# State-space stage of a language-model kernel: the two pairs of a round half a round apart

### What is the reference?

```python
h = h + _L1_attn_ref(_layernorm(h, axis=-1), ...)

def _L1_attn_ref(x, Lambda_re, Lambda_im, B_re, B_im, C_re, C_im, log_step):
    step = STEP_SCALE * jnp.exp(log_step)
    Lam = -jnp.abs(Lambda_re) + 1j * Lambda_im
    Lam_bar = jnp.exp(Lam * step)
    gamma = (Lam_bar - 1.0) / Lam
    Bc = (B_re + 1j * B_im) * gamma[:, None]
    Bu = jnp.einsum('blh,ph->blp', x, Bc.real) + 1j * jnp.einsum('blh,ph->blp', x, Bc.imag)
    A_el = jnp.broadcast_to(Lam_bar, Bu.shape)
    ...
    _, states = jax.lax.associative_scan(binop, (A_el, Bu), axis=1)
    y = jnp.einsum('blp,hp->blh', states.real, C_re) - jnp.einsum('blp,hp->blh', states.imag, C_im)
    return jax.nn.relu(y) + x
```

### Which lines change?

The work of each stream is cut into functions and put in a new order, by half rounds. In each half, pair b is scanned, pair t, whose scans were in the half before, is finished (outputs, relu, sum), and pair a, to be scanned in the next half, is centred, normed and multiplied by the input matrices. The first and last halves stand outside the loop. The outputs go to bank 2 in place of bank 0 and count on a semaphore of their own. The residual is loaded a second time into a tile of its own, and the load of the input waits only for the centring that reads the tile. No arithmetic operation is added or left out. Of the removed lines, whose old form stands above, only the first and last of a run are shown.

```diff
--- before.py
+++ after.py
@@ -1793,7 +1793,7 @@
     VS = ["norm"] + [f"{x}{q}" for q in range(2) for x in ("cos_part", "sin_part", "rotated", "states")] + ["relu", "out"]
     SSN = ["square", "log", "rstd"]
-    TS = ["center", "var", "bu0", "bu1", "y"]
+    TS = ["center", "var", "bu0", "bu1"]
     GS = [f"{x}{q}" for q in range(2) for x in ("back_cos", "back_sin")]
     with ExitStack() as ctx:
         def one(name, shape, dt=F32):
@@ -1810,13 +1810,15 @@
         w = one("small", [P, 24])
         bmat, bt = one("bmat", [P, 4, D]), one("bt", [P, 2, 2, P])
         c1, c2 = one("c1", [P, D]), one("c2", [P, D])
+        resid = sb("resid", [P, T])
         h, sq, xn = sb("h", [P, T]), sb("sq", [P, T]), sb("xn", [P, T])
         za, zb = sb("za", [P, T]), sb("zb", [P, T])
         y = sb("y", [P, 2, T])
         u1, u2 = sb("u1", [P, 2, T]), sb("u2", [P, 2, T])
         ho = sb("ho", [P, T])
         ps = [[ctx.enter_context(nc.psum_tensor(f"ssm_ps{s}{k}", [P, T], F32)) for k in range(4)] for s in STREAMS]
-        h_in, stored = ([sem(f"{n}{s}") for s in STREAMS] for n in ("h_in", "stored"))
+        h_in, res_in, stored = ([sem(f"{n}{s}") for s in STREAMS] for n in ("h_in", "residual_in", "stored"))
+        TY = [Steps(sem(f"tensor_outputs{s}"), ["y"]) for s in STREAMS]
         V = [Steps(sem(f"vector_steps{s}"), VS) for s in STREAMS]
         S = [Steps(sem(f"scalar_steps{s}"), SSN) for s in STREAMS]
         TE = [Steps(sem(f"tensor_steps{s}"), TS) for s in STREAMS]
@@ -1832,16 +1834,51 @@
         marks = {}
+        def halves(eng, half):
+
+            half((0, 0), None, None)
+            half((1, 0), (0, 0), None)
+            with eng.Fori(0, N - 1) as j:
+                half((0, j + 1), (1, j), (0, j))
+                half((1, j + 1), (0, j + 1), (1, j))
+            half(None, (1, N - 1), (0, N - 1))
+            half(None, None, (1, N - 1))
+
         @block.sync
         def _(sp):
             sp.dma_start(params[:, :], dram["params_ssm"]).then_inc(params_loaded, 16)
-            with sp.Fori(0, N) as i:
...
-                    sp.dma_start(dram["h3"][bass.ds(i * 2 + s, 1), :, :].rearrange("a p t -> (a p) t"), ho[s][:, :]).then_inc(stored[s], 16)
+
+            def load(s, i):
+                wait_before(sp, TE[s], i, "center")
+                sp.dma_start(h[s][:, :], dram["h2"][bass.ds(i * 2 + s, 1), :, :].rearrange("a p t -> (a p) t")).then_inc(h_in[s], 16)
+
+            def load_residual(s, i):
+                wait_before(sp, V[s], i, "out")
+                sp.dma_start(resid[s][:, :], dram["h2"][bass.ds(i * 2 + s, 1), :, :].rearrange("a p t -> (a p) t")).then_inc(res_in[s], 16)
+
+            def store(s, i):
+                wait_now(sp, V[s], i, "out")
+                sp.dma_start(dram["h3"][bass.ds(i * 2 + s, 1), :, :].rearrange("a p t -> (a p) t"), ho[s][:, :]).then_inc(stored[s], 16)
+
+            load(0, 0)
+            load(1, 0)
+            load_residual(0, 0)
+            load(0, 1)
+            load_residual(1, 0)
+            with sp.Fori(0, N - 2) as j:
+                load(1, j + 1)
+                store(0, j)
+                load_residual(0, j + 1)
+                load(0, j + 2)
+                store(1, j)
+                load_residual(1, j + 1)
+            load(1, N - 1)
+            store(0, N - 2)
+            load_residual(0, N - 1)
+            store(1, N - 2)
+            load_residual(1, N - 1)
+            store(0, N - 1)
+            store(1, N - 1)
             for s in STREAMS:
                 sp.wait_ge(stored[s], 16 * N)
@@ -1934,44 +1971,61 @@
             then(nc.vector.memset(decay[:, :], 1.0))
             ts(decay[:, :], decay[:, :], c(R), None, ALU.mult, ALU.bypass)
             marks["total"] = count[0]
-            with dve.Fori(0, N) as i:
...
-                    nc.vector.tensor_tensor(ho[s][:, :], ho[s][:, :], h[s][:, :], ALU.add).then_inc(V[s].mark("out"), 1)
+
+            def normed(s, i):
+                wait_now(dve, S[s], i, "rstd")
+                nc.vector.tensor_tensor(xn[s][:, :], ps[s][0][:, :], sq[s][:, :], ALU.mult).then_inc(V[s].mark("norm"), 1)
+
+            def scanned(s, i, q):
+                wait_now(dve, TE[s], i, f"bu{q}")
+                wait_now(dve, V[s], i, "states0") if q else wait_before(dve, V[s], i, "states1")
+                nc.vector.tensor_tensor(za[s][:, :], ps[s][2 * q][:, :], cos[:, :], ALU.mult).then_inc(V[s].mark(f"cos_part{q}"), 1)
+                nc.vector.tensor_tensor(zb[s][:, :], ps[s][2 * q + 1][:, :], sin[:, :], ALU.mult).then_inc(V[s].mark(f"sin_part{q}"), 1)
+                wait_now(dve, V[s], i, f"sin_part{q}")
+                nc.vector.tensor_tensor(zb[s][:, :], za[s][:, :], zb[s][:, :], ALU.add).then_inc(V[s].mark(f"rotated{q}"), 1)
+                wait_now(dve, V[s], i, f"rotated{q}")
+                wait_before(dve, G[s], i, f"back_sin{q}")
+                nc.vector.tensor_tensor_scan(y[s][:, q, :], decay[:, :], zb[s][:, :], 0.0, ALU.mult, ALU.add
+                                             ).then_inc(V[s].mark(f"states{q}"), 1)
+
+            def finished(s, i):
+                wait_now(dve, TY[s], i, "y")
+                dve.wait_ge(stored[s], i * 16)
+                nc.vector.scalar_tensor_tensor(ho[s][:, :], ps[s][2][:, :], 0.0, xn[s][:, :], ALU.max, ALU.add).then_inc(V[s].mark("relu"), 1)
+                wait_now(dve, V[s], i, "relu")
+                wait_load(dve, res_in[s], i)
+                nc.vector.tensor_tensor(ho[s][:, :], ho[s][:, :], resid[s][:, :], ALU.add).then_inc(V[s].mark("out"), 1)
+
+            def half(a, b, t):
+                if b is not None:
+                    scanned(*b, 0)
+                if t is not None:
+                    finished(*t)
+                if a is not None:
+                    normed(*a)
+                if b is not None:
+                    scanned(*b, 1)
+
+            halves(dve, half)
         @block.gpsimd
         def _(pool):
             for s in STREAMS:
                 nc.gpsimd.sem_inc(G[s].sem, len(GS))
             pool.wait_ge(setup_v, marks["total"])
-            with pool.Fori(0, N) as i:
...
-                        nc.gpsimd.tensor_tensor(u2[s][:, q, :], y[s][:, q, :], sin[:, :], ALU.mult).then_inc(G[s].mark(f"back_sin{q}"), 1)
+
+            def turned_back(s, i, q):
+                wait_now(pool, V[s], i, f"states{q}")
+                wait_before(pool, TY[s], i, "y")
+                nc.gpsimd.tensor_tensor(u1[s][:, q, :], y[s][:, q, :], cos[:, :], ALU.mult).then_inc(G[s].mark(f"back_cos{q}"), 1)
+                nc.gpsimd.tensor_tensor(u2[s][:, q, :], y[s][:, q, :], sin[:, :], ALU.mult).then_inc(G[s].mark(f"back_sin{q}"), 1)
+
+            def half(a, b, t):
+                if b is not None:
+                    turned_back(*b, 0)
+                    turned_back(*b, 1)
+
+            halves(pool, half)
         @block.scalar
         def _(act):
@@ -1984,44 +2038,64 @@
             nc.scalar.activation(c(SI), c(TS_), ACT.Sin).then_inc(setup_s, 1)
             nc.scalar.activation(c(CO), c(TC), ACT.Sin).then_inc(setup_s, 1)
             nc.scalar.preload_act_table_set("natural_log_exp_and_others")
-            with act.Fori(0, N) as i:
...
-                    nc.scalar.activation(sq[s][:, :], sq[s][:, :], ACT.Exp, scale=-0.5).then_inc(S[s].mark("rstd"), 1)
+
+            def root(s, i):
+                wait_now(act, TE[s], i, "center")
+                nc.scalar.activation(sq[s][:, :], ps[s][0][:, :], ACT.Square).then_inc(S[s].mark("square"), 1)
+                wait_now(act, TE[s], i, "var")
+                nc.scalar.activation(sq[s][:, :], ps[s][1][:, :], ACT.Ln, bias=par("eps")).then_inc(S[s].mark("log"), 1)
+                wait_now(act, S[s], i, "log")
+                nc.scalar.activation(sq[s][:, :], sq[s][:, :], ACT.Exp, scale=-0.5).then_inc(S[s].mark("rstd"), 1)
+
+            def half(a, b, t):
+                if a is not None:
+                    root(*a)
+
+            halves(act, half)
         @block.tensor
         def _(pe):
             for s in STREAMS:
                 nc.tensor.sem_inc(TE[s].sem, len(TS))
+                nc.tensor.sem_inc(TY[s].sem, 1)
             pe.wait_ge(params_loaded, 16)
             pe.wait_ge(setup_v, marks["bmat"])
             nc.tensor.transpose(ps[0][0][:, 0:P], bmat[:, 2:4, :].rearrange("p a d -> p (a d)"), par("ident")).then_inc(setup_pe, 1)
             pe.wait_ge(setup_v, marks["total"])
-            with pe.Fori(0, N) as i:
...
-                    nc.tensor.matmul(ps[s][1][:, :], par("avg2"), sq[s][:, :], start=True, stop=True).then_inc(TE[s].mark("var"), 1)
+
+            def center(s, i):
+                wait_load(pe, h_in[s], i)
+                wait_before(pe, V[s], i, "sin_part0")
+                nc.tensor.matmul(ps[s][0][:, :], par("cen2"), h[s][:, :], start=True, stop=True).then_inc(TE[s].mark("center"), 1)
+                wait_now(pe, S[s], i, "square")
```

(33 more changed lines are left out.)

### Where does the old version spend its time?

The page is one execution under the profiler, slowest core; times in us unless marked ns, Lnnn a source line. Parts: engine busy times, 40 slices in busy tenths (PEclk is TensorE's granted clock), DMA queues, the critical chain, the costliest instruction groups (busy, mean ns, idle before and its releaser), DMA issues. The chain is left out here.

```text
span 6443.2 us, 87658 instructions
## 1 busy us (share of the span) xinstructions
PE 5460.9 (85%) x26599; PEld 3224.7 (50%) x26599; DVE 3212.4 (50%) x4804; ACT 3121.5 (48%) x4629; POOL 2385.8 (37%) x1678
## 2 busy tenths in 40 slices
PE   3656563699999999999999999989744899979999
PEld 1222232577777777777777777733211333333333
DVE  4555513355555555555555555522343344446666
ACT  1333321466666666666666666646401344434443
POOL 6777500454455455455445445400032122210000
PEclk8777776899999999999999999989877899989999
DMA  1111122111111111111111111011001100000000
GB/s 43 34 36 33 25 103 85 56 51 47 49 47 48 48 47 53 46 47 54 47 48 50 47 49 47 28 34 36 27 26 55 40 20 20 18 35 20 18 16 15
DMA packets 200729, 265.54 MB, mean 41 GB/s; under 512 B 79776, under 2 KB 84256, under 8 KB 199872
## 3 DMA queue, kind: packets, MB, share of 16 engines
q1 hardware_dynamic: 181600, 243.32, 12.5%
q0 software_dynamic: 18688, 17.07, 1.4%
HBM read 202.53 MB, written 57.74 MB: 40 GB/s over the span
## 5 line engine op out<-in xcount | busy, mean ns | idle before, releaser
L1486 PE MATMUL attn_logits<-attn_psi_high,attn_fq_high 128*128 128x512 f32 (+1 forms) x3072 | 1323.0, 431 | 69.3 <-POOL attn_psi_low L1201 56.5
L1201 POOL TENSOR_TENSOR attn_psi_low<-attn_psi,attn_psi_high 128x1536 fp32r<-128x1536 f32 x256 | 894.3, 3494 | 1231.9 <-ACT attn_psi_high L1278 1231.9
L1380 DVE TENSOR_REDUCE attn_nmax<-attn_logits 128x1 f32<-128x512 f32 x1024 | 705.4, 689 | 1286.5 <-PE attn_logits L1486 1278.4
L1486 PE MATMUL attn_logits<-attn_psi_high,attn_fq_low 128*128 128x512 f32 (+1 forms) x3072 | 1211.1, 394 | 0.0
L1486 PE MATMUL attn_logits<-attn_psi_low,attn_fq_high 128*128 128x512 f32 (+1 forms) x3072 | 1210.5, 394 | 0.0
L1288 ACT ACTIVATE attn_prob<-attn_logits,attn_nmax 128x512 f32<-128x512 f32 x1024 | 702.0, 686 | 824.6 <-DVE attn_nmax L1380 823.8
L1366 DVE SCALAR_TENSOR_TENSOR attn_psi<-attn_fk,attn_coef_c,attn_psi 128x512 f32<-128x512 f32 (+1 forms) x768 | 699.6, 938 | 100.2 <-POOL attn_fk L1181 51.8
L1486 PEld LDWEIGHTS attn_logits<-attn_psi_high,attn_fq_high 128*128 128x128 f32 (+1 forms) x3072 | 578.4, 188 | 332.5 <-issue 123.2
L1486 PEld LDWEIGHTS attn_logits<-attn_psi_high,attn_fq_low 128*128 128x128 f32 (+1 forms) x3072 | 576.9, 188 | 134.9
L1486 PEld LDWEIGHTS attn_logits<-attn_psi_low,attn_fq_high 128*128 128x128 f32 (+1 forms) x3072 | 583.6, 190 | 106.4 <-issue 15.1
L1437 PE MATMUL attn_turning<-sb_params_attn,attn_prob 128*128 128x128 f32 x4096 | 616.8, 272 | 5.8 <-ACT attn_prob L1288 3.1
(11 more groups left out here) (391 smaller groups left out, 7416.4 us busy)
## 6 DMA issues: line engine op xcount, KB each, us to landing
attn_raw<-qk SPq DMA_DIRECT2D x128, 128.0 KB
attn_raw<-qk SPq DMA_DIRECT2D x128, 112.0 KB
tokens<-qkv_qkv SPq DMA_DIRECT2D x16, 768.0 KB, 3.4
attn_raw<-qk SPq DMA_DIRECT2D x128, 96.0 KB
attn_raw<-qk SPq DMA_DIRECT2D x128, 80.0 KB
token_emb<-hash_tables,token_idx POOLq DMA_INDIRECT x512, 2.4
qk<-qkv_qk SPq DMA_DIRECT2D x16, 512.0 KB
attn_raw<-qk SPq DMA_DIRECT2D x128, 64.0 KB
```

What stands on the lines that cost most here:

```text
L1201: nc.gpsimd.tensor_tensor(psi_lo[g % 2][:, :, :], psi[g % 2][:, :, :], psi_hi[g % 2][:, :, :].bitcast(F32), ALU.subtract).then_inc(psi_low ...
L1380: nc.vector.tensor_reduce(nmax[:, g % 2, t:t + 1], L[t][:, :], AX, ALU.max, negate=True).then_inc(maxes.sem, 1)
L1486: last = nc.tensor.matmul(L[t][:, :], a[n % 2][0:w, c, tt], b[g % 2][0:w, c, :], start=c == 0 and b is psi_hi and a is fq_high, stop=c == ...
```

### How long did it take before?

| | before |
|---|---|
| median of 3 runs (lowest to highest) | 6423.88 us (6423.62 to 6440.52) |
| the profiled execution's own time | 6444.83 us |
| its span | 6443.2 us |
| granted TensorE clock, mean of the span | 0.921 |
| busy over the span: PE, DVE, ACT, POOL | 5460.9 (85%), 3212.4 (50%), 3121.5 (48%), 2385.8 (37%) us |
| first scan and last scan of the state-space stage start at | 4669.2 and 4940.7 us |

### What happened to the run time?

Change in run time: -1.6%.

| | before | after |
|---|---|---|
| median of 4 runs | 6428.07 us | 6329.89 us |
| lowest to highest | 6423.62 to 6440.52 us | 6322.78 to 6335.47 us |
| ratio, 95% interval | | 0.984, 0.9825 to 0.9855 |
| state-space stage, first centring to the next stage's first load, profiled | 4653.0 to 4955.0: 302.0 us | 4650.9 to 4854.1: 203.2 us |

The change saves 98.2 us between the medians, and the stage itself is 98.8 us shorter in the profiles. (The two profiled executions lie further apart, 6443.2 and 6331.8 us; of the 12.6 us more, 11.4 are in the next but one stage, causal attention, which the change doesn't touch: its first products to the last stage's took 720.7 and 709.3 us.) The clock of the whole span is 0.928, against 0.921.

The account below looks back on a forecast made before the run. No engine but a chain through all bounds the state-space stage; 15 halves of 12.6 us plus 26 make 215 us against 300, saving 85, less 5, so 80 of 6423.88: 6345 us expected, range 6322 to 6378.

Parts of the forecast that it names:

- A round of 37.55 us before, 300 us for the stage: State-space stage before the change: scan to same scan takes 37.55 us, and 8 such rounds make 300 us.
- GpSimd's way from scan to outputs, 3.4 us: In each half, after the last scan, GpSimd rotates back before TensorE forms the outputs: 3.4 us.
- The outputs, 3.8 us: In each half, TensorE forms the outputs after GpSimd's rotation back, taking 3.8 us as in the profile before.
- Relu, sum and norm, 2.0 us: VectorE's steps after the outputs in each half: relu and sum 0.69 us each, norm 0.65 us, together 2.0 us.
- A scan group of 3.7 us: One more VectorE scan group closes each half, estimated from VectorE's total at 3.7 us, adds stretched while GpSimd works.
- The chain through GpSimd sets the half, and centring and variance matter only at the lower clock: Half bound by rotation, outputs, VectorE steps and scan group, 12.6 us; centring and variance add time only at TensorE's 1.2 GHz.
- A half of 12.6 us, filling and draining 26 us: State-space stage after the change: 15 whole halves of 12.6 us plus filling and draining of 26 us, 215 us.
- 5 us for waits and more code: Some 5 us taken off the 85 us saving for further same-engine waits and loads of more code.
- The strongest way to the other side: All TensorE work at 1.2 GHz, centring and variance before outputs: half 20.6 us, time about 6468 us; slower given 0.02.

### Why was the prediction right, and where its sum was off?

The forecast was 6345 us (6322 to 6378), a saving of 79 us, because centring, norm and input products of one pair would run beside the scans of the other. The measured time is 6329.89 us: the direction held, and so did the overlap that was to bring the gain, while what sets the length of a half was only in part what the forecast named. The saving is 98.2 us, larger than forecast. That the time lies inside the range is in part luck, as misses offset each other: with the outputs' term alone put right (2.0 us in place of 3.8) the forecast's own sum gives 15 x 10.8 + 26 = 188 us for the stage and about 6317 us, below the range.

The main cause is that the way from the load through centring and norm to the input products no longer lies between one pair's outputs and the next scans. That gave 98.8 us in the stage (302.0 to 203.2), in two nearly equal parts. With the load, the residual's tile and the outputs' bank changed alone, in the old order, the stage took 253.4 us and the kernel 6379.86 us: 48.6 us of the stage, because the next centring no longer waits for the last addition and a load (5.67 us a round before) and follows the outputs at the higher clock (1.98 us in place of 3.49). The new order gave the other 50.2 us, in which the overlap and the shorter outputs are not told apart: in the old order with own load the first stream's outputs still took 3.84 us. These are steps in one sequence; the order alone was not tried. With the old bank and the old load it couldn't stand as written, since the centring, which comes ahead of the outputs in TensorE's order, would wait for a load that waits for those outputs' sum.

Point by point:

- **A round of 37.55 us before, 300 us for the stage.** The stage took 302.0 us in the same profile; held.
- **GpSimd's way from scan to outputs, 3.4 us.** 3.0 us after the change (two products of 1.28 and 1.72 us). Held.
- **The outputs, 3.8 us.** They took 2.0 us. This term was the most mis-sized. The 3.84 us were read behind 11.64 us of TensorE idling; with that stretch filled by extra products in the kernel before, they took 2.1 us (the kernel as a whole 6424.83 us, ratio 0.9996, as later products slowed down). The prediction carried a duration of the lower level, from a stretch with a granted clock of 0.78, into one where the outputs run at the higher.
- **Relu, sum and norm, 2.0 us.** 2.75 us in the half where the sum met GpSimd's product (relu at 4734.99, norm ends 4737.74) and about 2.1 us where it did not. The prediction let the collision cost only the adds of the scan group; it moved to the scan (2.08 in place of 1.22 us) and the sum (1.41 in place of 0.69 us).
- **A scan group of 3.7 us.** 4737.66 to 4740.91, 3.3 us, the second of a half being nearly free of collisions.
- **The chain through GpSimd sets the half, and centring and variance matter only at the lower clock.** This step missed. Relu to relu, the halves after the change take three sizes: 10.5 us, 10.9 to 11.2 us where the sum collides, and 12.6 to 12.9 us behind input products of 5.40 us in place of 3.70. The smallest is the same 10.47 us that was left with seven eighths of GpSimd's rotation taken out (stage 189.2 us in place of 203.2), so it belongs to the circle of input products, centring, square, variance, outputs, relu, sum and norm. The same circle adds up to the others: from relu to the first input product 2.07 us, or 2.61 to 2.80 with the collision, input products 3.54 or 5.23, centring to variance 1.71, variance 1.05, outputs 2.0 to 2.1. In all fourteen halves that have every step the outputs start 1.05 to 1.06 us after the variance products start, as they do with the rotation cut, so TensorE never waited for GpSimd there. GpSimd's chain came close, though, with 0.05 to 0.15 us to spare in nine of them, and it acts through its collision with the sum. What the forecast held to be hidden is the floor at full clock too.
- **A half of 12.6 us, filling and draining 26 us.** The 15 whole halves took (4843.2 - 4672.4) / 15 = 11.4 us each, 18 us less in all. The first half took 10.9, the second 10.6 and the last 10.9 us, 32.4 together, 6 us more. That makes 203 in place of 215 us.
- **5 us for waits and more code.** No run shows this term: the stage saved 98.8 us and the time 98.2 us.

The halves behind slow input products show in the timeline after the change, here of three halves:

```profile
4692.60 3.70 PE L2079 MATMUL ssm_ps<-ssm_xn,ssm_bt 128*128 128x512 f32 x8 [2.85 <-DVE ssm_xn L1977]
...
4703.61 5.40 PE L2079 MATMUL ssm_ps<-ssm_xn,ssm_bt 128*128 128x512 f32 x8 [2.76 <-DVE ssm_xn L1977]
...
4713.61 0.69 DVE L1994 SCALAR_TENSOR_TENSOR ssm_ho<-ssm_ps,ssm_xn 128x512 f32<-128x512 f32 x1 [2.69 <-PE ssm_ps L2087]
...
4724.08 0.69 DVE L1994 SCALAR_TENSOR_TENSOR ssm_ho<-ssm_ps,ssm_xn 128x512 f32<-128x512 f32 x1 [1.16 <-PE ssm_ps L2087]
```

The same eight instructions take 3.70 or 5.40 us after nearly the same idle time. After the 5.40 us VectorE waits 2.69 us for the outputs, in the half behind it 1.16 us. What makes one half slow and the next not stays open. The granted clock goes with it, as two stretches show (start and end, length, busy time of PE, PEld, DVE, ACT and POOL, then clock, DMA share and GB/s):

```profile
4703.60:4713.60 10.00, 9.26 (x20) 3.21 (x20) 7.01 (x8) 1.92 (x3) 5.44 (x4) 0.83 0.22 79
4713.60:4724.00 10.40, 7.56 (x20) 2.62 (x20) 9.04 (x11) 1.91 (x3) 3.96 (x3) 1.00 0.24 76
```

The strongest way to the other side, all of TensorE's work at the lower level and a half of 20.6 us, did not come about: the round around 4703.6 us, shown above, has 0.83 in its slow part and 1.00 in the rest. That case was also mis-sized. Its 7.7 us for the outputs doubled the 3.84 us, which were a duration of the lower level already; with 3.84 us, and half of it for centring and variance, its own sum gives 3.4 + 1.9 + 3.8 + 2.0 + 3.7 = 14.8 us a half and 15 x 14.8 + 35 = 257 us for the stage, a faster kernel and not a slower one. And it left out the input products, which lie in the circle.

### What carries over to other kernels?

When every engine of a stage stands half idle, look for the chain of one round and for the buffer whose last reader holds up the first step of the next; giving that reader a copy of its own, with a bank of its own for the outputs, was worth as much here as the new order. A duration read behind a long idle stretch of TensorE (11.64 us here) was one at the lower clock: before it goes into the sum of a denser schedule, take it from a stretch where TensorE was busy ahead of it. After an overlap, count the work that stands in one engine's queue ahead of the critical step as a circle of its own; two circles of nearly the same length mean that shortening one gives little: with seven eighths of GpSimd's rotation taken out, the shortest half stayed at 10.47 us.

### What did the runs show of the hardware?

- The four output products of a pair took 3.84 us behind 11.64 us of TensorE idling, and 2.1 us with the idle stretch filled; filling it lengthened products later in the round (input products 7.13 us before, 8.83 us in every second round; centring 3.49 us before, 3.78 us), and the time stayed the same (6424.83 us, ratio 0.9996).
- VectorE's operations with two inputs in SBUF and GpSimd's products delay each other: the scan takes 1.22 us alone and 2.08 us when it starts behind the start of a GpSimd product, whose own time goes from 1.27 to 1.72 us when it starts during VectorE's add. VectorE's products with one input in PSUM kept their 0.67 to 0.69 us. With GpSimd's products cut to 64 columns, every scan was 1.22 us. The Trainium skill, "SBUF — State Buffer", section "SBUF: two separate sides", has it that the pair of ports that the two engines share is an exclusive lock, held for the whole instruction by the one that starts first. The trace agrees: the scan that began at 4731.93 us ended 1.07 us after GpSimd's product (4732.94), nearly its own full length.
